# Folding the pooled residual into one mixing matrix, and the language adapter's first product with it

## What was changed

The row scale s = 1/(row sum x count) is applied to the 128x128 probabilities instead of to the 128x512 product, and the identity is added there, so M = I + diag(s) P and x3 = M x2 is one product. ScalarE copies x3 from PSUM to SBUF. The transposition of M, which takes the place of that of P, is also the right-hand operand of the adapter's first product: with G = x2 W1, which uses the transposed x2 that the scores need anyway, (x3 W1) transposed = G transposed times M transposed. That is one 128x128x128 product more, and the four transpositions of x3 and ScalarE's copy of them go. b2 is loaded as a tile broadcast over the rows, added to x3 by VectorE, and the one-hot product is removed with its set-up. The steps of the tail are placed anew in the three engines' sequences.

```diff
@@ -308,7 +309,6 @@
         lw1_flat = lw1[:, :, :, :].rearrange("p k t a -> p (k t a)")
         cwibT = [flat[:, n * 512:(n + 1) * 512] for flat in (hidden_flat, lw1_flat) for n in range(2)]
         st_cwoa = [gamma_b[:, 0, :], gamma_b[:, 1, :], beta_b[:, 0, :], beta_b[:, 1, :]]
-        lb2_stage = lw2[0:96, 0, :]
 
         def load_wi(eng, r):
             eng.dma_start(st_wi[r % 2].rearrange("p (t d) -> p t d", t=4),
...
@@ -815,17 +812,7 @@
             v.tensor_copy(pix_offs, a4).then_inc(set_ready, 1)
             evacuate_low(8)
             dve.wait_ge(small_in, 16 * SMALL)
-            link(v.tensor_scalar(vneg[:, :], ident[:, :], 0.0, avc[:, 0:1], ALU.mult, ALU.subtract))
-
-
-            dve.wait_ge(lb2_in, 48)
-            for n in range(2):
-
-                link(v.tensor_copy(lb2_parts[:, :], lb2_stage))
-                for m in range(n + 1, 3):
-                    rows = slice(32 * m, 32 * m + 32)
-                    link(v.tensor_tensor(lb2_stage[rows, :], lb2_stage[rows, :], lb2_parts[rows, :], ALU.subtract))
-            v.tensor_copy(lb2_parts[:, :], lb2_stage).then_inc(set_ready, 1)
+            v.tensor_scalar(vneg[:, :], ident[:, :], 0.0, avc[:, 0:1], ALU.mult, ALU.subtract).then_inc(set_ready, 1)
 
             evacuate_low(4)
             window = {}
...
@@ -1011,30 +998,37 @@
                     v.tensor_tensor_reduce(out=now, in0=mid_ps[:, 0:T], in1=now, scale=1.0, scalar=3e38,
                                            op0=ALU.add, op1=ALU.min, accum_out=neg_max[:, k:k + 1]).then_inc(masked_ready, 1)
 
-                def add_pooled(k):
+                def mix_probs():
+
+                    n = c * 2
+                    dve.wait_ge(probs_ready, n + 2)
+                    link(v.reciprocal(pool_scale[:, :], row_sum[:, :]))
+                    link(v.tensor_tensor(pool_scale[:, :], pool_scale[:, :], inv_count[:, bass.ds(n, 2)], ALU.mult))
+                    for k in range(2):
+                        v.scalar_tensor_tensor(probs[:, k, :], probs[:, k, :], pool_scale[:, k:k + 1], ident[:, :],
+                                               ALU.mult, ALU.add).then_inc(mix_ready, 1)
+
+                def add_bias(k):
 
                     n = c * 2 + k
-                    ps, x3 = pool_scale[:, k:k + 1], x2[:, 1 - q, k, :]
-                    if k == 0:
-                        dve.wait_ge(probs_ready, n + 2)
-                        link(v.reciprocal(pool_scale[:, :], row_sum[:, :]))
-                        link(v.tensor_tensor(pool_scale[:, :], pool_scale[:, :], inv_count[:, bass.ds(n, 2)], ALU.mult))
-                    dve.wait_ge(pooled_ps, n + 1)
-                    v.scalar_tensor_tensor(x3, pooled_in[k][:, :], ps, x3, ALU.mult, ALU.add).then_inc(x3_ready, 1)
+                    dve.wait_ge(x3_ready, n + 1)
+                    dve.wait_ge(lang_in[k], c * 64 + 64)
+                    ge(dve, stored[k], c * 16)
+                    v.tensor_tensor(y[:, k, :], x2[:, 1 - q, k, :], b2_b[:, k, :], ALU.add).then_inc(bias_added, 1)
 
                 def adapted(k):
 
                     n = c * 2 + k
                     yk = y[:, k, :]
                     dve.wait_ge(adapt_ps, n + 1)
-                    ge(dve, stored[k], c * 16)
-                    v.tensor_tensor(yk, wide_ps[:, :], x2[:, 1 - q, k, :], ALU.add).then_inc(adapt_read, 1)
+                    dve.wait_ge(bias_added, n + 1)
+                    v.tensor_tensor(yk, x3_ps[k][:, :], yk, ALU.add).then_inc(adapt_read, 1)
 
                 def centre(b, k):
 
                     yk = y[:, k, :]
                     dve.wait_ge(squares, b * 2 + (k + 1))
-                    dve.wait_ge(lang_in[k], b * 48 + 48)
+                    dve.wait_ge(lang_in[k], b * 64 + 64)
                     link(v.scalar_tensor_tensor(yk, yk, neg_mean[:, k:k + 1], gamma_b[:, k, :], ALU.add, ALU.mult))
 
                 def finish(b):
...
@@ -1144,6 +1138,9 @@
                 hidden_low(3)
                 if warp:
                     weigh_rows(1)
+                if tail:
+                    mix_probs()
+                if warp:
                     products(2, 4, 8)
                     next_fractions(1)
                     products(2, 8, 12)
...
@@ -1157,17 +1154,16 @@
                 hidden_low(4)
                 if warp:
                     add_warp(0)
-                if tail:
-                    add_pooled(0)
-                if warp:
                     products(2, 20, 28)
                 if tail:
-                    add_pooled(1)
+                    add_bias(0)
                 if warp:
                     products(2, 28, HALF)
                     add_column(2, 1)
                     offsets(3, 3)
                 hidden_low(5)
+                if tail:
+                    add_bias(1)
                 if warp:
                     products(3, 0, 4)
                     add_column(2, 2)
...
@@ -1274,8 +1270,8 @@
                 c, w = i - 1, i + 1
                 ffn, tail, warp = there(i, 0), there(i, 1), there(i, -1)
 
-                def copy_T(k, filled):
-                    act.wait_ge(filled, c * 2 + (k + 1))
+                def copy_T(k):
+                    act.wait_ge(x2T_ps, c * 2 + (k + 1))
                     s.activation(xT[:, k, :, :].rearrange("p t c -> p (t c)"), tr_ps[:, :], ACT.Copy).then_inc(xT_ready, 1)
 
                 def attend(k):
...
@@ -1298,27 +1294,33 @@
                 def moments(b, k):
                     n = b * 2 + k
                     act.wait_ge(adapt_read, n + 1)
-                    s.activation(beta_b[:, k, :], y[:, k, :], ACT.Identity, accum_out=row_total[:, k:k + 1]).then_inc(totals, 1)
+                    ge(act, squares, n)
+                    s.activation(unread, y[:, k, :], ACT.Identity, accum_out=row_total[:, k:k + 1]).then_inc(totals, 1)
                     act.wait_ge(totals, n + 1)
                     s.activation(neg_mean[:, k:k + 1], row_total[:, k:k + 1], ACT.Copy, scale=-1.0 / D).then_inc(means, 1)
                     act.wait_ge(means, n + 1)
-                    s.activation(beta_b[:, k, :], y[:, k, :], ACT.Square, bias=neg_mean[:, k:k + 1],
+                    s.activation(unread, y[:, k, :], ACT.Square, bias=neg_mean[:, k:k + 1],
                                  accum_out=square_sum[:, k:k + 1]).then_inc(squares, 1)
 
-                steps = {2: [(copy_T, 0, x2T_ps)], 3: [(copy_T, 1, x2T_ps), (attend, 0)], 4: [(attend, 1)],
+                def copy_x3(k):
+                    act.wait_ge(pooled_ps, c * 2 + (k + 1))
+                    s.activation(x2[:, 1 - q, k, :], x3_ps[k][:, :], ACT.Copy).then_inc(x3_ready, 1)
+
+                def copy_x2_lw1(k):
+                    act.wait_ge(g_ps, c * 2 + (k + 1))
+                    s.activation(x2_lw1[:, k, :], mid_ps[:, 0:T], ACT.Copy).then_inc(g_ready, 1)
+
+                steps = {2: [(copy_T, 0)], 3: [(copy_T, 1), (attend, 0)], 4: [(attend, 1)],
                          6: [(exponentials, 0)], 7: [(exponentials, 1)], 8: [(copy_probs, 0)], 9: [(copy_probs, 1)],
-                         11: [(copy_T, 0, x3T_ps)], 12: [(copy_T, 1, x3T_ps)],
-                         13: [(adapter_relu, 0)], 14: [(adapter_relu, 1)]}
+                         10: [(copy_x3, 0), (copy_x2_lw1, 0)], 11: [(copy_x3, 1), (copy_x2_lw1, 1)],
+                         12: [(adapter_relu, 0)], 13: [(adapter_relu, 1)]}
 
 
                 def language():
 
                     act.sem_clear(act_chain)
                     ge(act, h_ready, c * 2)
-                    ge(act, adapt_ps, c * 2)
                     s.activation(lb1_now[:, :], lb1_img[:, bass.ds(c * 2, 2)], ACT.Copy).then_inc(act_chain, 1)
-                    s.activation(lang_now[:, :, :], lang_hot[0:96, bass.ds(c * 2, 2)].unsqueeze(2).broadcast_to([96, 2, T]),
-                                 ACT.Copy).then_inc(lang_ready, 1)
                     act.wait_ge(act_chain, 1)
 
                 def project_in():
...
@@ -1476,7 +1481,7 @@
 
                 def probs_T(k):
                     n = c * 2 + k
-                    pe.wait_ge(probs_ready, n + 1)
+                    pe.wait_ge(mix_ready, n + 1)
                     if k:
                         pe.wait_ge(probsT_ready, n)
                     else:
...
@@ -1489,41 +1494,38 @@
                     if k:
                         ge(pe, adapt_read, n - 1)
                     else:
-                        pe.wait_ge(xT_ready, c * 4 + 2)
-                    t.matmul(pooled_in[k][:, :], probsT[:, k, :], x2[:, 1 - q, k, :], start=True, stop=True).then_inc(pooled_ps, 1)
-
-                def x3_T(k):
+                        pe.wait_ge(xT_ready, n + 2)
+                    t.matmul(x3_ps[k][:, :], probsT[:, k, :], x2[:, 1 - q, k, :], start=True, stop=True).then_inc(pooled_ps, 1)
+
+                def adapter_first(k):
                     n = c * 2 + k
-                    pe.wait_ge(x3_ready, n + 1)
-                    pe.wait_ge(xT_ready, c * 4 + (k + 2))
```

(60 more changed lines are left out.)

## The program it belongs to

```python
x1 = x  + warp(x)                              # bilinear gather, rigid transform
x2 = x1 + ffn(x1)                              # 512 -> 2048 -> 512, relu, low-rank experts
# pooling: x3
p  = softmax(where(mask, scores(x2), -1e30))   # [128, 128] per image
x3 = x2 + (p @ x2) / cnt                       # cnt: per row
# language adapter: y, with W1, b1, W2, b2, gamma, beta picked per image
h  = relu(x3 @ W1 + b1)                        # 512 -> 128
x  = x3 + h @ W2 + b2                          # 128 -> 512
y  = (x - mean) / sqrt(var + 1e-5) * gamma + beta
out = x3 + y
```

## Where the time went without the edit

| | before |
|---|---|
| median of 3 runs | 2043.69 us (2041.38 to 2043.97) |
| profiled execution | 2042.64 us, span 2041.0 us |
| TensorE (PE) busy | 1941.8 us, 95% |
| VectorE (DVE) busy | 1833.9 us, 90% |
| ScalarE (ACT) busy | 1012.4 us, 50% |
| GpSimd (POOL) busy | 1022.7 us, 50% |
| mean granted TensorE clock | 0.984 |
| DMA over the span | 302.98 MB, mean 148 GB/s |

### Profiler output for the unedited kernel

The page is one execution under the profiler, slowest core; times in us unless marked ns, Lnnn a source line. Parts: engine busy times, 40 slices in busy tenths (PEclk is TensorE's granted clock), DMA queues, the critical chain, the costliest instruction groups (busy, mean ns, idle before and its releaser), DMA issues.

```text
span 2041.0 us, 51990 instructions
## 1 busy us (share of the span) xinstructions
PE 1941.8 (95%) x15166; PEld 1303.3 (64%) x15166; DVE 1833.9 (90%) x6410; ACT 1012.4 (50%) x2676; POOL 1022.7 (50%) x1066
## 2 busy tenths in 40 slices
PE   4559999999999999999999999999999999999996
PEld 2336667666666676666666666666676666666763
DVE  8889999999999999999999999999999999999932
ACT  2434545555555455555545555555455555554533
POOL 5314474666454564544774645654544664765101
PEclk9779999999999999999999999999999999999998
DMA  9965565665567556655665665556656655663222
GB/s 219 253 190 141 129 144 142 155 159 148 137 155 165 147 142 160 153 144 136 162 149 154 141 168 140 139 145 171 147 145 151 159 149 135 152 163 120 77 81 72
DMA packets 340309, 302.98 MB, mean 148 GB/s; under 512 B 186562, under 2 KB 264460, under 8 KB 339642
## 3 DMA queue, kind: packets, MB, share of 16 engines
q1 hardware_dynamic: 294234, 184.03, 35.6%
q0 software_dynamic: 42624, 109.35, 21.9%
q10 hardware_dynamic: 3168, 6.29, 1.0%
HBM read 273.71 MB, written 65.70 MB: 166 GB/s over the span
## 4 chain that ended last, share of the span: by engine, by line
PE 65%; DVE 12%; DMA 6%; issue 6%; POOL 6%; ACT 3%; DVEq 2%; SPq 0%; POOLq 0%; ACTq 0%
PE bank L1573 25%; PE bank L1535 22%; POOL work L611 5%; DMA work<-strips,gather_now 4%; PE bank L1391 3%; DVE work L900 2%; PE bank L1467 2%; PE bank L1566 2%; DVE experts L900 2%; PE bank L1510 2%; PE bank L1520 2%; PE bank L1493 2%; PE bank L1542 2%; DVEq L879 1%; PE bank L1586 1%
## 5 line engine op out<-in xcount | busy, mean ns | idle before, releaser
L611 POOL DMA_INDIRECT work<-strips,gather_now x512 | 784.0, 1531 | 155.0 <-issue 135.2
L1535 PE MATMUL bank<-x1T,wiT 128*128 128x256 f16 x6144 | 757.3, 273 | 6.2 <-ACT hidden_parts L1360 6.2
L1573 PE MATMUL bank<-woT,hidden_parts 128*128 128x512 f16 x3072 | 738.7, 380 | 0.0
L1535 PEld LDWEIGHTS bank<-x1T,wiT 128*128 128x128 f16 x6144 | 598.1, 98 | 143.2 <-issue 45.8
L1573 PEld LDWEIGHTS bank<-woT,hidden_parts 128*128 128x128 f16 x3072 | 279.7, 98 | 287.9
L1358 ACT ACTIVATE hidden<-bank 128x256 f32<-128x256 f32 x512 | 196.4, 384 | 477.9 <-PE bank L1542 444.3
L900 DVE TENSOR_TENSOR work<-work 128x72 f32<-128x72 f32 x2112 | 387.3, 284 | 43.3 <-DMA work<-strips,gather_now 31.9
L900 DVE TENSOR_TENSOR experts<-work 128x72 f32<-128x72 f32 x1984 | 359.4, 283 | 0.5
L607 POOL TENSOR_TENSOR gather_now<-group_now,no_offset 128x8 int32<-128x8 int32 x64 | 28.5, 445 | 429.9 <-DVE experts L900 372.8
L995 DVE TENSOR_TENSOR hidden_parts<-hidden,hidden_parts 128x512 f16<-128x512 f32 x256 | 175.1, 684 | 22.0 <-ACT hidden_parts L1360 21.9
L1360 ACT ACTIVATE hidden_parts<-bank 128x256 f16<-128x256 f32 x512 | 193.9, 379 | 0.0
(11 more groups left out here) (207 smaller groups left out, 2449.5 us busy)
## 6 DMA issues: line engine op xcount, KB each, us to landing
strips<-in_x_dram SPq DMA_DIRECT2D x64, 532.0 KB
lw<-in_L_cond_W_dram SPq DMA_DIRECT2D x128, 256.0 KB, 4.8
xs<-in_x_dram SPq DMA_DIRECT2D x64, 256.0 KB, 3.0
experts<-ib_dram SPq DMA_DIRECT2D x64, 256.0 KB
gamma_b<-in_L_cond_gamma_dram SPq DMA_DIRECT2D x64, 256.0 KB, 5.5
x<-in_L_cond_beta_dram POOLq DMA_DIRECT2D x64, 256.0 KB, 5.4
out_dram<-y SPq DMA_DIRECT2D x64, 256.0 KB, 2.1
work<-strips,gather_now POOLq DMA_INDIRECT x512
```

Source lines behind the costliest of these rows:

```text
L611: g.indirect_dma_start(out=win[:, k, gi, :], out_offset=None, in_=first_half if isinstance(a, int) and a == 0 else flat, in_offset=bass.In ...
L1535: t.matmul(b[:, 0:2 * T], wiT[:, ws, m, tile(f)], x1T[:, xs_, m, :], start=(m == 0 and ws + xs_ == 0), stop=False)
L1573: last = t.matmul(down_ps[k][:, :], hidden_parts[:, hs, f % RING, k * T:(k + 1) * T], woT[:, ws, f, :], start=(first and n == 0), stop=False)
```

## Forecast, written ahead of the run

TensorE's own work was taken to set the period of a pair, with VectorE close behind. 2043.7 - 28 (saving) + 11 (losses) + 2 (last pair) - 1 (b2's set-up dropped) = 2028 us, range 2010 to 2050.

## Timing with the edit

About level: a run takes 0.36% more time than it did.

| | before | after |
|---|---|---|
| median, run side by side | 2043.83 us (2039.5 to 2045.51, 6 runs) | 2051.02 us (2046.34 to 2054.61, 6 runs) |
| profiled execution, span | 2042.64, 2041.0 us | 2050.98, 2049.3 us |
| TensorE busy | 1941.8 us | 1927.6 us |
| VectorE busy | 1833.9 us | 1841.6 us |
| ScalarE busy | 1012.4 us | 1009.4 us |

The ratio is 1.0036, 95% interval 1.0023 to 1.0050: the change makes the kernel slower, by 0.36%. TensorE has 14 us less to do, by busy time, and ends later.

What follows compares the result with a forecast made beforehand.

Steps and rivals of the forecast that it cites:

- What TensorE saves: On TensorE, per image, four x3 transpositions (0.44 us) and the bias product (0.22) go, one 0.22 us product comes: 28 us.
- When M is ready: On VectorE behind hidden_low: M ready at about 1032.2 us, TensorE wants it at 1032.35, and earlier when it runs ahead.
- What eats into the saving: VectorE's added work in thin idle time, the wait for M and the gather together take 11 us off the 28.
- ScalarE's in-order wait for G: At tile 10 it stalls VectorE, TensorE then waits for x1; 1 us a pair beyond the saving, 2075 us; slower 0.16.
- VectorE's load: VectorE exchanges one full-width pass, gains two 128-column operations per pair, about 0.3 us each, against 6% idle time.
- The gather: In 5 of about 17 pairs VectorE waited up to 3.0 us; these gain little, b2's 256 KB per image lengthens transfers.
- The last pair: At the end of the kernel the weights land later and the G copies lie bare: 2 us added.

## Looking back

### Why the prediction was wrong

The prediction was 2028 us and a faster kernel; it took 2051.02 us against 2043.83, a ratio of 1.0036.

**The main cause.** The change takes 0.97 us of work per pair from TensorE, and TensorE loses 0.95 us per pair behind the FFN's second product, most of it waiting for the mixing matrix M, which VectorE makes too late in its fixed order, behind a 0.95 us pass of the warp. On top of that ScalarE's order puts a wait for G ahead of the warp's weights. VectorE then waits 2.1 us in each pair for a hidden tile, and 0.9 us of that went when ScalarE copied G behind those weights. Moving M ahead of that one pass, with nothing else changed, gave 2029.81 us against the changed kernel's 2051.02; moving it 0.63 us later gave 2073.89; G's copy behind the warp's weights alone gave 2042.19, and both moves together 2020.25.

**What TensorE saves: right, slightly low.** The prediction took 0.88 us per pair, 28 us in all, from four transpositions and a bias product less and one small product more. By starts of TensorE's groups the three terms are 0.88, 0.53 and 0.44 us, 0.97 net. With M made ahead of the warp's pass and G copied behind the warp's weights, the steady period fell from 58.67 to 57.66 us, and the 31 periods together took 29.5 us less. Of that the profiled execution gave back 4.9 us in the last pair's tail and 3.8 us before the first transposition; by the medians that kernel is 22.5 us faster than the kernel before (2020.25 against 2042.74 beside it).

**When M is ready: the step that failed.** The prediction put M at 1032.2 us of the trace before, just ahead of TensorE's 1032.35, counting the hidden tile's pass and M's own operations. It left out `weigh_rows(1)`, which the diff shows between the two. Its length was to be had from the same trace, where it is the pass at L924, right behind that hidden tile's (start and length in us):

```profile
1031.54 0.96 DVE L924 TENSOR_TENSOR experts<-experts,work 128x768 f32<-128x768 f32 x1
```

With it M stands 0.8 us behind TensorE's need. The prediction also said that TensorE would want M earlier when it ran ahead, and gave that no price of its own: a margin of 0.15 us stood against a saving of 0.88 us a pair.

Two lines of the changed kernel's trace show the wait: M's passes run from 563.81, and TensorE starts on M at 564.22, after 0.50 us of idling.

```profile
563.81 0.61 DVE L1008 SCALAR_TENSOR_TENSOR probs<-probs,pool_scale,ident 128x128 f32<-128x128 f32 x2
564.22 0.33 PE L1489 MATMUL bank<-ident,probs 128*128 128x128 f32 x1 [0.50 <-DVE probs L1008]
```

**What eats into the saving: the term that was too small.** For VectorE's thin idle time, for M and for the gather together the prediction took 11 us off the 28. The three savings measured 0.97 us a pair, 30 us over 31 periods, and yet the periods together grew by 3.3 us, so 33 us were lost.

**ScalarE's in-order wait for G: the right mechanism, held to be unlikely.** It was told as the way to a slower kernel, at 2075 us, with TensorE then waiting for x1. ScalarE did wait 2.2 us for G in every pair and VectorE 2.1 us for the hidden tile behind it. But TensorE's wait came at M (11.8 us between 500 and 1500 us), not at x1 (0.5 us). Copying G behind the warp's weights gave 9 us, alone and again on top of M's move. The Trainium skill, "Trainium Architecture — The Big Picture", section "Inside one NeuronCore", says that every engine has an instruction stream of its own and that semaphores alone tie them together. The traces agree: in the changed kernel ScalarE started the warp's passes only behind its 2.2 us wait for TensorE; with G's copy put behind them they started, in the pair looked at, 1.3 us ahead of the product G instead of 1.3 us after its start.

**VectorE's load: not what bound.** VectorE is busy 941 of 1000 us in the changed kernel against 938 before, and 963 with both moves, with a shorter period. Its idle 6% looked thin, but the amount of work as a whole did not bind. What VectorE does ahead of M lies on the path all the same: 49% of the changed kernel's chain that ended last is VectorE's.

**The gather: no part of the loss.** The prediction let pairs that wait for the gather gain little, and held b2's transfers against them. VectorE waited 14.6 us for the gather between 500 and 1500 us before, and not at all after. With both moves no such wait came back either, though b2's 16.8 MB were loaded. Without b2's load the changed kernel's period was 58.72 against 58.79 us.

**The last pair: 2 us given, 4.4 measured.** The weights' last transfer ended 11.6 us after VectorE's normalizing passes of the pair before (L1039) in the changed kernel, 9.7 us after them (L1045) before. In the two traces the step from that transfer to the adapter's first product with these weights:

```profile
2021.28 3.85 DMA gamma_b<-in_L_cond_gamma_dram
2025.22 1.13 PE bank L1510 x8
```

```profile
2023.80 6.03 DMA gamma_b<-in_L_cond_gamma_dram
2029.87 2.09 PE bank L1508 x8
```

The upper two lines are before, the lower two after. The same eight products take 1.13 and 2.09 us. The granted clock was 1.00 from 2021 to 2030 us before and 0.50, the 1.2 GHz level, from 2024 to 2034 us after. Ahead of those products the transfer ends later after the change. The stretch with the wait for it:

```profile
2024.00:2030.00 6.00, 2.95 (x10) 1.92 (x9) 0.79 (x2) 0.77 (x2) 0.00 (x0) 0.50 0.68 206
```

The Trainium skill, "TensorE: Matmul & The Clock Gate", section "What's actually happening", says that the throttled clock is the default and that activity lifts it. The fall of the clock agrees: TensorE did nothing from 2017.50 to 2019.80 us, and then the clock was 0.50. In the profile of the kernel without b2's load the tail was 24.3 us, 5.1 shorter, and those eight products took 1.17 us; but its median, 2049.23 us, was only 1.8 below the changed kernel's. How much of the 4.4 us is the transfer, how much the clock and how much the longer chain through G was not taken apart.

**What stays open.** With M early but G's order as it was, steady periods ran from 57.80 to 59.42 us. In the longest TensorE waited 1.44 us at the first step of the adapter's first product (979.38 us) for the transfer of the adapter's weights, so a transfer can hold TensorE up once the other waits are gone; whether b2's load makes that wait was not tried, and the other long pairs were not followed up. Nor was it settled in full where the 0.9 us went that the later copy of G took off VectorE's wait: the period fell by 0.4 us, and in the one pair looked at VectorE's second pass of x1's transposition started 0.38 us later, counted from the hidden tile's pass.

### What to carry to other kernels

When the busiest engine loses work, look at every value it takes from another engine's fixed order and compare the margin with the saving: here 0.97 us saved met a new value that came 0.8 us too late, and nothing was gained. Count the whole sequence in front of the new value, and put it ahead of work that nobody waits for; the same holds for a wait that is put in front of work that is ready. A quick test of such a loop is to move the producer by a known time: 0.63 us later cost 23 us over 31 pairs, one pass earlier gave back 21.

### What was not expected of the hardware

In the last pair TensorE's clock stayed at 0.50 for some 16 us of work. TensorE did nothing from 2017.50 to 2019.80 us, at a granted clock of 1.00, waiting for M; from 2019.80 to 2036.00 us the clock was 0.50, with TensorE busy 11.73 of 16.20 us. In the kernel before the clock fell as well, to 0.51 from 2016.00 to 2019.50 us with TensorE busy 3.04 of 3.50 us, and was back at 1.00 from 2019.50 to 2033.00 us. The transpositions of x3, which the change removes, do not explain that return, as the first of them started at 2019.98 us, when the clock was up again. Why it came back there and not after the change stays open.
